# Constant products ahead of an attention, exponentials placed between copies, a last batch in halves, and fewer waits in the front

## The chip, the cores and the metric

One core of a Trainium2 chip. The metric is device time of one execution in microseconds (us), median of several runs. TensorE (PE; its weight loads are PEld), VectorE (DVE), ScalarE (ACT) and GpSimd (POOL) each run their own stream of instructions; SyncE (SP) issues most transfers. The streams meet in semaphores that the kernel sets by hand.

## The reference

For x of 8 batches x 128 tokens x 256 channels:

```python
x = x + mixer(lora(x))          # state space mixer, 32 heads of 64, width 2048
x = x + ffn(attention(x))

# lora: H = x W^T, plus s[i] * (x A[i]^T) B[i]^T for the batch's adapter i
# mixer: z, x, b, c, a_log = split(h W_in^T); decay = exp(-exp(a_log))
#   per head: S_t = S_{t-1} * decay_t + x_t b_t^T ; y_t = S_t c_t + x_t D
#   y = layernorm(y * silu(z)) * gamma + beta ; out = y W_out^T
# attention: 8 query heads, 4 key heads of 32; q, k normalised and rotated,
#   new rows written to a paged cache, softmax over a window of 128 keys, W_o
def _bitlinear(x, w):
    rms = rsqrt(max(mean(w * w), EPS))
    w_quant = clip(round(w * rms), -1, 1) / rms
    scale = 127.0 / max(max(abs(x), axis=-1), EPS)
    x_quant = clip(round(x * scale), -128, 127) / scale
    return einsum('bsd,fd->bsf', x_quant, w_quant)
# ffn: bitlinear 256 -> 1024, gelu, bitlinear 1024 -> 256
```

## The kernel before

Channels or tokens lie on 128 partitions. `bank` is PSUM as eight banks of 512 float32 columns. Large tiles are reused as views of `y_T` (`y_flat`), so the profile calls many of them `y_T`.

**Front** (to about 38 us). SP issues the inputs in one row (L373 to L389): `aT`, `xT`, `wcT`, `bT`, the adapter index, `scal`, then the whole table `con` (identity, eight identities for the scans, a column index for the masks, and narrow columns, among them the adapter number `adapter_of`), and behind it `kvl`, `wa`, `wbc`, `wxz`, `gam`, `woutT`. TensorE forms h0 = lora(x) in two halves of 512 tokens (L1408, L1414, L1419); L1419 needs `xam`, the rank products masked by `amask` (DVE, L879 and L893), and `amask` needs `con`. ACT takes the high part of h0 (`h0hi`, L634), DVE the rest (`low_part`, L903); six products of both (L1426 to L1428) per half give the log decays, ACT makes the decays (L637, L640), SP writes them to memory and reads them back to all partitions (L392, L395). `beta_rows` (L911, L915) sums beta times the rows of `woutT` into `bw`, 16 steps on DVE; five of them stand between the second and third low part, eleven behind the decays. `states` (L1442 to L1445) makes eight products of B and C for the first group of heads, in two banks in turn; each is copied by ACT (`evict`, L648) before its bank is used again. ACT loads its Silu table by a dummy operation ahead of the first copy (L712).

**Mixer** (to about 315 us). Eight groups of four heads in a loop, four pairs of batches each: `products` of B and C (L1462), `gates` and `inputs` (L1477 to L1491), `mix` (L1501, L1510). DVE turns the decays into a matrix by a scan (L966), multiplies it with the products (`gT`, L992) and finishes y (L1004, L1007).

**Norm, QKV, turn** (to about 382 us). Output product L1543, QKV L1581, the queries of the last four batches L1595; DVE sums their squares (`query_sums`, `s_qmsq`, L1155 to L1160), makes the eight masks (L1310), and TensorE then waits for the rows of batch 0 that POOL gathers (L611, `s_kv`).

**Attention and FFN** (rounds n = 0 to 7). In round n, TensorE runs: `scores(n + 1)` (L1652), the FFN output of n - 3 (L1753), the output product of n - 1 (`attention_out`, L1694), the transposes of the probabilities of n in four quarters q (`probabilities`, L1686, banks 5 and 6 in turn), between them `rounded` (L1719, hidden values) and `ffn_input` (L1670), `keys(n + 2)` (L1638), `hidden(n - 1)` (L1705), and the product of probabilities and values (`weighted`, L1737: first the values, then the same weights with ones, which gives the sums). ACT copies the quarters (`probabilities_out`, L833), loads its Gelu table by a dummy (L846), copies keys (L825), takes Gelu of n - 1 (L859), loads the Exp table (L816) and does the eight exponentials of n + 1 (`exps`, L816). DVE quantises (L1295 to L1305), adds masks and takes maxima (`masked`, L1280), and divides by the sums (`weights_out`, L1323 to L1331). A quarter q is transposed once exponentials 2q and 2q + 1 are there and the quarter two before is copied.

**Last batch** (from 463.5 us): `weighted(7)`, `hidden(6)`, `attention_out(7)`, the FFN output of 5, then input, hidden product, Gelu, quantising, eight transposes, a copy (`turned_out`, L1353), the output product and `finished` (L1368) for batch 7, each on its whole width, with the rest of batch 6 between.

## Time and profile before

| | |
|---|---|
| timed runs, median (lowest to highest) | 483.49 us (482.39 to 483.91) |
| profiled execution: its own time, its span | 482.45 us, 480.6 us |
| mean granted TensorE clock | 0.982 |
| busy: PE, DVE, ACT, POOL | 442.9, 347.1, 240.1, 133.6 us |
| chain that ended last, by engine | PE 77%, ACT 10%, DVE 4%, DMA 3%, issue 3% |

Busy times of PE overlap from one matmul to the next, and their ends are modelled. The chain that ended last is followed back from the last instruction, at each step to what released it. In a timeline each row gives the start, the time, engine, line, operation and names, and in brackets how long the engine had been idle and what released it. The granted clock is 1.00 at TensorE's 2.4 GHz and 0.50 at 1.2 GHz.

### The profile page before, as it was taken

Reading aid. Unit: us, or ns where it says so; the run is one execution under the profiler, and the core shown is the slowest. Engines: PE = TensorE matmul, PEld = TensorE weight load, DVE = VectorE, ACT = ScalarE, POOL = GpSimd, SP = SyncE. Lnnn points to the kernel's source line nnn. Section 1 sums busy time; section 2 is a strip of 40 time slices with the busy share of each in tenths; the row PEclk is TensorE's granted clock in tenths of the full one; section 3 lists DMA queues with packets and bytes.
Section 4 is the critical chain, followed back from the end, with each engine's and each line's share of the span. In section 5 each row is a group of like instructions: output and inputs, shape, how many; then the busy total and the mean of one; then the engine's idle time right before and its main releaser. Section 6 shows DMA issues by size and latency. Waiting matters only on the chain.

```text
span 480.6 us, 9563 instructions
## 1 busy us (share of the span) xinstructions
PE 442.9 (92%) x3475; PEld 363.6 (76%) x3482; DVE 347.1 (72%) x719; ACT 240.1 (50%) x447; POOL 133.6 (28%) x146
## 2 busy tenths in 40 slices
PE   6889999999999999999999999999999298888874
PEld 2468979879889889889789788888898265565552
DVE  0777784994985877967958947845556667899866
ACT  1253553454454444534535535323154268999972
POOL 1764721422401503303303100335421475000000
PEclk9999999999999999999999999999999759999999
DMA  7547344243323423432322200811100111000000
GB/s 249 222 74 235 105 132 87 55 120 87 78 97 87 131 67 64 131 87 82 104 98 66 44 1 1 302 51 55 45 11 24 38 34 53 2 12 24 13 13 33
DMA packets 26906, 38.63 MB, mean 80 GB/s; under 512 B 2869, under 2 KB 22841, under 8 KB 26496
## 3 DMA queue, kind: packets, MB, share of 16 engines
q1 hardware_dynamic: 25472, 35.98, 25.1%
q0 software_dynamic: 1408, 2.33, 1.9%
q8 instruction: 14, 0.23, 0.2%
q14 instruction: 12, 0.10, 0.1%
HBM read 36.96 MB, written 2.23 MB: 82 GB/s over the span
## 4 chain that ended last, share of the span: by engine, by line
PE 77%; ACT 10%; DVE 4%; DMA 3%; issue 3%; SPq 1%; POOL 0%; POOLq 0%; DVEq 0%; ACTq 0%
PE bank L1543 12%; PE bank L1462 7%; PE bank L1442 7%; PE bank L1510 7%; PE bank L1444 6%; PE bank L1445 6%; PE bank L1477 4%; PE bank L1491 3%; PE bank L1490 3%; PE bank L1489 3%; PE bank L1478 3%; PE bank L1479 3%; PE bank L1501 3%; ACT nwt L816 3%; PE bank L1686 3%
## 5 line engine op out<-in xcount | busy, mean ns | idle before, releaser
L966 DVE TENSOR_TENSOR_SCAN dec<-dec,con 128x1024 f32<-128x1024 f32 x32 | 76.1, 2379 | 2.7 <-DMA dec<-dec_scratch 2.7
L648 ACT COPY bcT<-bank 128x512 f32<-128x512 f32 x64 | 37.5, 588 | 49.5 <-PE bank L1445 49.5
L1543 PE MATMUL bank<-woutT,y_T 128*128 128x257 f32 x256 | 58.0, 380 | 0.0
L992 DVE TENSOR_TENSOR gT<-bank,dec 128x512 f32<-128x512 f32 x64 | 40.8, 680 | 21.1 <-PE bank L1462 20.9
L685 ACT ACTIVATE sz<-bank 128x512 f32<-128x512 f32 x32 | 19.1, 598 | 73.8 <-PE bank L1479 70.4
L1442 PE MATMUL bank<-h0hi,wbc_hi 128*128 128x512 f32 x128 | 52.5, 410 | 0.6 <-ACT bcT L648 0.6
L1543 PEld LDWEIGHTS bank<-woutT,y_T 128*128 128x128 f32 x256 | 47.8, 190 | 6.4
L1444 PE MATMUL bank<-h0lo,wbc_hi 128*128 128x512 f32 x128 | 50.2, 392 | 0.0
L1445 PE MATMUL bank<-h0hi,wbc_lo 128*128 128x512 f32 x128 | 49.9, 390 | 0.0
L1004 DVE TENSOR_TENSOR ysum<-bank,xd 128x512 f32<-128x512 f32 x32 | 22.1, 690 | 34.0 <-PE bank L1510 24.0
L549 POOL TENSOR_SCALAR woutT<-woutT,gam 128x256 f32<-128x256 f32 x16 | 14.8, 924 | 103.8 <-PE bank L1510 103.8
L1477 PE MATMUL bank<-h0hi,wxz_hi 128*128 128x256 f32 x128 | 39.4, 308 | 0.0
L1462 PE MATMUL bank<-bcT 64*128 64x128 f32 x512 | 37.2, 285 | 0.0
L1489 PE MATMUL bank<-wxz_hi,h0hi 128*128 128x256 f32 x128 | 36.2, 283 | 0.0
L1490 PE MATMUL bank<-wxz_lo,h0hi 128*128 128x256 f32 x128 | 36.2, 283 | 0.0
L1491 PE MATMUL bank<-wxz_hi,h0lo 128*128 128x256 f32 x128 | 36.2, 283 | 0.0
L1479 PE MATMUL bank<-h0hi,wxz_lo 128*128 128x256 f32 x128 | 36.1, 282 | 0.0
L1478 PE MATMUL bank<-h0lo,wxz_hi 128*128 128x256 f32 x128 | 36.1, 282 | 0.0
L1462 PEld LDWEIGHTS bank<-bcT 64*128 64x128 f32 x512 | 31.1, 187 | 6.6 <-issue 5.6
L1510 PE MATMUL bank<-gT,x_sb 128*64 128x128 f32 x512 | 35.0, 279 | 0.1
L1442 PEld LDWEIGHTS bank<-h0hi,wbc_hi 128*128 128x128 f32 x128 | 24.0, 187 | 10.2 <-ACT bcT L648 3.3
L1510 PEld LDWEIGHTS bank<-gT,x_sb 128*64 128x64 f32 x512 | 27.3, 136 | 5.5 <-issue 5.2
(250 smaller groups left out, 1000.2 us busy)
## 6 DMA issues: line engine op xcount, KB each, us to landing
dec<-dec_scratch SPq DMA_DIRECT2D x32, 512.0 KB, 5.2
wbc<-in_wbc SPq DMA_DIRECT2D x8, 512.0 KB, 6.1
wxz<-in_wxz SPq DMA_DIRECT2D x8, 512.0 KB, 3.5
woutT<-in_woutT SPq DMA_DIRECT2D x1, 2080.0 KB, 11.3
nwt<-in_w SPq DMA_DIRECT2D x2, 1024.0 KB, 8.7
x<-in_x SPq DMA_DIRECT2D x2, 512.0 KB, 4.7
newkv_scratch<-kvrow SPq DMA_DIRECT2D x8, 128.0 KB, 1.7
out_x<-y_T SPq DMA_DIRECT2D x8, 128.0 KB, 1.7
```

The costliest lines, as they stand in the source:

```text
L966: nc.vector.tensor_tensor_scan(of, of, eye, 0.0, ALU.mult, ALU.add).then_inc(s_scan, 1)
L1442: nc.tensor.matmul(bank[:, u % 2, :], wbc_hi[:, k, ms], h0hi[:, k, sl], start=k == 0, stop=False)
L1444: nc.tensor.matmul(bank[:, u % 2, :], wbc_hi[:, k, ms], h0lo[:, k, sl], start=False, stop=False)
L1445: last = nc.tensor.matmul(bank[:, u % 2, :], wbc_lo[:, k, ms], h0hi[:, k, sl], start=False, stop=k == KD - 1)
L1462: last = nc.tensor.matmul(bank[:, 2 + 2 * s + e, b * PT + i * T:b * PT + (i + 1) * T], bcT[rows, i, ts], bcT[rows, 2 + i, ts], start=True, ...
L1477: nc.tensor.matmul(to, wxz_hi[:, k, zs], h0hi[:, k, pair], start=k == 0, stop=False)
L1478: nc.tensor.matmul(to, wxz_hi[:, k, zs], h0lo[:, k, pair], start=False, stop=False)
L1489: nc.tensor.matmul(to, h0hi[:, k, ts], wxz_hi[:, k, 0:GW], start=k == 0, stop=False)
L1490: nc.tensor.matmul(to, h0hi[:, k, ts], wxz_lo[:, k, 0:GW], start=False, stop=False)
L1491: last = nc.tensor.matmul(to, h0lo[:, k, ts], wxz_hi[:, k, 0:GW], start=False, stop=k == KD - 1)
L1510: last = nc.tensor.matmul(bank[e * HP:(e + 1) * HP, 6, i * PT + b * T:i * PT + (b + 1) * T], x_sb[:, s, b * GW + h * HP:b * GW + (h + 1) * ...
L1543: last = nc.tensor.matmul(bank[:, 4 + n % 2, 0:DM + 1], y_T[:, c, n * T:(n + 1) * T], woutT[:, c, 0:DM + 1], start=c == 0, stop=c == FT - 1)
```

## The change

Line numbers of the changed kernel differ by 2 to 83; names are the same.

1. `con` is loaded in two pieces, the narrow columns first with a semaphore of their own (`s_col`); `amask` waits for these alone, the scans for the rest. All 16 beta rows stand behind the decays. The first `evict` comes ahead of the Silu dummy.
2. TensorE gets eight products of constants (`awake`) between the last query rows and the keys of batch 0, into bank 0, whose values nothing reads: four of 512 columns, behind each of the four query sums, four of 256, behind masks 1, 3, 5 and 7.
3. ACT loads the Exp table by a dummy ahead of the first keys, and does exponentials 6 and 7 of each batch between the copies of quarters 1 and 2.
4. The last batch: sums ahead of values, the sums in bank 2; the maximum of batch 6 ahead of the attention's quantising; the hidden product, Gelu, maximum, rounding, transposes (banks 4 and 0) and their copies (ACT and DVE) in two halves, and the output product of batch 6 around the transposes of 7.

```diff
@@ sync
-            sp.dma_start(con[:], d["con"]).then_inc(s_con, 16)
+            sp.dma_start(con[:, C_INV:], d["con"][:, C_INV:]).then_inc(s_col, 16)
+            sp.dma_start(con[:, 0:C_INV], d["con"][:, 0:C_INV]).then_inc(s_con, 16)
@@ scalar
-            nc.scalar.activation(std[:, 0:1], ones[:, 0:1], ACT.Silu)
             for u in range(8):
                 evict(0, 0, u)
+                if u == 0:
+                    nc.scalar.activation(std[:, 0:1], ones[:, 0:1], ACT.Silu)
...
+            nc.scalar.activation(std[:, 0:1], ones[:, 0:1], ACT.Exp)
             keys_out(0)
             keys_out(1)
-            exps(0)
+            exps(0, 0, 6)
             for n in range(B + 1):
                 if n < B:
-                    probabilities_out(n, 0, 4)
+                    probabilities_out(n, 0, 2)
+                    exps(n, 6, 8)
+                    probabilities_out(n, 2, 4)
...
+                    else:
+                        for c in range(2):
+                            act.wait_ge(s_h, m + 1 + c)
+                            nc.scalar.activation(hid[:, m % 2, c * 512:(c + 1) * 512], bank[:, 5 + c, :],
+                                                 ACT.Gelu, scale=back[:, 0, m:m + 1]).then_inc(s_gelu, 1)
                 if n + 1 < B:
-                    exps(n + 1)
+                    exps(n + 1, 0, 6)
...
+            act.wait_ge(s_gt, B)
+            act.wait_ge(s_f, B - 2)
+            nc.scalar.activation(gqT[:, 1, 0:512], bank[:, 4, 0:256].bitcast(F16), ACT.Identity, bias=magic[:, 2:3]).then_inc(s_gte, 1)
@@ vector
-            dve.wait_ge(s_con, 16)
+            dve.wait_ge(s_col, 16)
...
             low_part(0)
             low_part(1)
-            beta_rows(0, 5)
             low_part(2)
             low_part(3)
...
-            beta_rows(5, FT)
+            beta_rows(0, FT)
...
+            dve.wait_ge(s_con, 16)
             scans(0, 0, 0, 3)
...
+            hidden_maximum(B - 2)
             attention_quantised(B - 1)
-            hidden_quantised(B - 2)
+            hidden_scaled(B - 2)
             finished(B - 3)
-            hidden_quantised(B - 1)
+            hidden_halves(B - 1)
+            dve.wait_ge(s_gt, B + 1)
+            dve.wait_ge(s_f, B - 2)
+            nc.vector.tensor_scalar(gqT[:, 1, 512:1024], bank[:, 0, 0:256].bitcast(F16), HALF_MAGIC, None, ALU.subtract).then_inc(s_gtl, 1)
             finished(B - 2)
-            turned_out(B - 1)
             finished(B - 1)
@@ tensor
+            def awake(cols):
+
+                nc.tensor.matmul(bank[:, 0, 0:cols], ident, con[:, 0:cols], start=True, stop=True)
+
+            for m in range(QL, B):
+                pe.wait_ge(s_qmsq, m - QL + 1)
+                awake(512)
+            for n in (1, 3, 5, 7):
+                pe.wait_ge(s_mask, n)
+                awake(256)
...
-                for to in range(2):
+                for to in range(2) if n < B - 1 else (1, 0):
...
             rounded(B - 2)
-            ffn_output(B - 2)
-            rounded(B - 1)
+            ffn_output(B - 2, 0, FFT // 2)
+            rounded_half(B - 1, 0)
+            rounded_half(B - 1, 1)
+            ffn_output(B - 2, FFT // 2, FFT)
             ffn_output(B - 1)
```

How the streams stand at three places. First ACT, from the first key copies to the copies of round 1 (`nwt` are the scores, `kq` the keys, `y_T` the transposed probabilities); before:

```order
L825 COPY kq<-bank 128x256 [waits s_kt] x2
L816 ACT_TABLE_LOAD
L816 ACTIVATE nwt<-nwt,nb 128x256 [waits s_nb]
L816 ACTIVATE nwt<-nwt,nb 128x256 x3
L816 ACTIVATE nwt<-nwt,nb 128x256 [waits s_nb]
L816 ACTIVATE nwt<-nwt,nb 128x256 x3
L833 COPY y_T<-bank 128x512 [waits s_pt] x4
L825 COPY kq<-bank 128x512 [waits s_sc,s_kt]
L816 ACTIVATE nwt<-nwt,nb 128x256 [waits s_nb]
L816 ACTIVATE nwt<-nwt,nb 128x256 x7
L833 COPY y_T<-bank 128x512 [waits s_pt] x4
```

and with the change:

```order
L843 ACT_TABLE_LOAD
L843 ACTIVATE std<-ones 128x1
L829 COPY kq<-bank 128x256 [waits s_kt] x2
L820 ACTIVATE nwt<-nwt,nb 128x256 [waits s_nb]
L820 ACTIVATE nwt<-nwt,nb 128x256 x3
L820 ACTIVATE nwt<-nwt,nb 128x256 [waits s_nb]
L820 ACTIVATE nwt<-nwt,nb 128x256
L837 COPY y_T<-bank 128x512 [waits s_pt] x2
L820 ACTIVATE nwt<-nwt,nb 128x256 x2
L837 COPY y_T<-bank 128x512 [waits s_pt] x2
L829 COPY kq<-bank 128x512 [waits s_sc,s_kt]
```

The table load stands ahead of the key copies, and two exponentials stand between the second and third copy of a round; no other table load is added.

Second DVE in the front, from the mask of adapters to the scans, before (of the address steps the first and last stand):

```order
L893 TENSOR_TENSOR y_T<-bank,amask 128x512
L903 TENSOR_TENSOR h0lo<-bank,h0hi 128x512 x2
L911 TENSOR_SCALAR bw<-woutT,gam 128x256
L915 SCALAR_TENSOR_TENSOR bw<-woutT,gam,bw 128x256 x4
L903 TENSOR_TENSOR h0lo<-bank,h0hi 128x512 x2
L931 TENSOR_SCALAR kvs<-kvl 128x8
...
L956 CAST offf<-offi 128x16
L958 MEMSET y_T 32x8
L915 SCALAR_TENSOR_TENSOR bw<-woutT,gam,bw 128x256 x11
L966 SCALAR_TENSOR_TENSOR dec<-dec,con 128x1024 x3
```

and with the change:

```order
L909 TENSOR_TENSOR y_T<-bank,amask 128x512
L919 TENSOR_TENSOR h0lo<-bank,h0hi 128x512 x4
L946 TENSOR_SCALAR kvs<-kvl 128x8
...
L971 CAST offf<-offi 128x16
L973 MEMSET y_T 32x8
L927 TENSOR_SCALAR bw<-woutT,gam 128x256
L931 SCALAR_TENSOR_TENSOR bw<-woutT,gam,bw 128x256 x15
L981 SCALAR_TENSOR_TENSOR dec<-dec,con 128x1024 x3
```

The five rows have left the low parts of h0 and stand, with the other eleven, between the decays and the first scans.

Third DVE in the last batch, from the last division to the end, with the change (`amax` of `bank` is the attention's maximum, `amax` and `ahalf` of `y_T` those of hidden values):

```order
L1347 TENSOR_TENSOR y_T<-bank,y_T 128x256
L1379 TENSOR_REDUCE amax<-y_T 128x1
L1311 TENSOR_REDUCE amax<-bank 128x1
...
L1386 TENSOR_SCALAR y_T<-y_T,qscale 128x1024
L1424 SCALAR_TENSOR_TENSOR y_T<-bank,back,x 128x256
L1392 TENSOR_REDUCE ahalf<-y_T 128x1 x2
L1395 TENSOR_TENSOR amax<-ahalf 128x1
...
L1401 TENSOR_SCALAR y_T<-y_T,qscale 128x512 x2
L1453 TENSOR_SCALAR y_T<-bank 128x512
L1424 SCALAR_TENSOR_TENSOR y_T<-bank,back,x 128x256 x2
```

The maximum of batch 6 (L1379) has moved ahead of the attention's (L1311), and batch 7 has its maximum, rounding and copy in halves.

## Rows read from the trace of the kernel before

**Rows 1.** Timelines, 0 to 33 us: start us, us, engine line op, idle before.
```profile
11.34 0.19 PEld L1414 LDWEIGHTS bank<-y_T 128*128 128x128 f32 x1 [0.24 <-issue]
...
11.54 0.29 DVE L879 TENSOR_SCALAR amask<-adf,con,scal 128x8 f32<-128x8 f32 x1 [2.20 <-DMA con<-in_con]
...
13.29 1.95 PE L1419 MATMUL bank<-y_T 128*128 128x512 f32 x4 [0.93 <-DVE y_T L893]
...
19.98 4.01 DVE L915 SCALAR_TENSOR_TENSOR bw<-woutT,gam,bw 128x256 f32<-128x256 f32 x4
...
25.25 0.50 PE L1426 MATMUL bank<-h0hi,wa_hi 128*128 128x512 f32 x1 [1.74 <-DVE h0lo L903]
...
28.22 1.28 ACT L712 ACT_TABLE_LOAD   x1
...
30.24 0.50 PE L1442 MATMUL bank<-h0hi,wbc_hi 128*128 128x512 f32 x1 [0.56 <-ACT bcT L648]
```

**Rows 2.** Timelines of 382 to 402 us (the turn, rounds 0 and 1).
```profile
382.75 0.45 PE L1638 MATMUL bank<-con,kv_old 128*128 128x128 f32 x1 [8.21 <-DMA kv_new<-newkv_scratch,wini]
...
383.87 2.09 PE L1652 MATMUL bank<-kq 32*128 32x256 f32 x16 [0.46 <-ACT kq L825]
...
387.00 1.28 ACT L816 ACT_TABLE_LOAD   x1
...
391.19 3.82 PE L1686 MATMUL bank<-con,nwt 128*128 128x128 f32 x16
...
395.04 0.59 ACT L833 COPY y_T<-bank 128x512 f32<-128x512 f32 x1 [0.27 <-PE bank L1686]
...
397.55 1.15 PE L1652 MATMUL bank<-kq 32*128 32x256 f32 x16
...
400.97 0.59 ACT L833 COPY y_T<-bank 128x512 f32<-128x512 f32 x1 [1.52 <-PE bank L1686]
```

**Rows 3.** Windows: stretch, its us, busy us of five engines, granted clock, DMA.
```profile
374.80:378.20 3.40, 0.00 (x0) 0.00 (x0) 3.16 (x15) 1.17 (x6) 0.00 (x0) 1.00 0.13 45
391.80:395.20 3.40, 3.40 (x17) 2.98 (x16) 2.07 (x13) 1.92 (x4) 3.08 (x4) 0.50 0.17 37
421.07:431.11 10.04, 8.64 (x97) 6.24 (x96) 9.17 (x35) 9.65 (x18) 0.00 (x0) 1.00 0.05 15
472.20:475.60 3.40, 1.78 (x19) 1.26 (x20) 2.85 (x7) 1.76 (x2) 0.00 (x0) 1.00 0.12 39
```

**Rows 4.** Timelines of PE and ACT in a steady round.
```profile
430.14 1.04 PE L1686 MATMUL bank<-con,nwt 128*128 128x128 f32 x8
...
431.11 1.04 ACT L833 COPY y_T<-bank 128x512 f32<-128x512 f32 x2
...
432.48 1.14 ACT L833 COPY y_T<-bank 128x512 f32<-128x512 f32 x2 [0.33 <-PE bank L1686]
```

**Rows 5.** Timeline of DVE, and chain that ended last, first group.
```profile
35.80 2.29 DVE L966 TENSOR_TENSOR_SCAN dec<-dec,con 128x1024 f32<-128x1024 f32 x1 [1.81 <-DMA dec<-dec_scratch]
...
43.52 2.48 DVE L992 TENSOR_TENSOR gT<-bank,dec 128x512 f32<-128x512 f32 x4
...
47.44 1.02 PE bank L1510 x16
```

**Rows 6.** Timelines of ACT, PE and DVE, last batch.
```profile
466.54 1.11 ACT L859 ACTIVATE y_T<-bank,back 128x1024 f32<-128x1024 f32 x1 [1.54 <-PE bank L1705]
...
467.22 1.13 PE L1694 MATMUL bank<-woT,y_T 128*128 128x256 f32 x4 [0.78 <-DVE y_T L1331]
...
468.39 0.42 DVE L1295 TENSOR_REDUCE amax<-bank 128x1 f32<-128x256 f32 x1 [1.22 <-PE bank L1694]
...
472.97 1.22 DVE L1295 TENSOR_REDUCE amax<-y_T 128x1 f32<-128x1024 f32 x1 [0.44 <-ACT y_T L859]
...
474.67 0.75 DVE L1305 TENSOR_SCALAR y_T<-y_T,qscale 128x1024 f32<-128x1024 f32 x1
...
476.13 0.69 DVE L1353 TENSOR_SCALAR y_T<-bank 128x1024 bf16<-128x1024 f16 x1 [0.32 <-PE bank L1719]
```

111 lines of the change are left out of this document (79 added, 32 removed).

## The prediction, made before the changed kernel ran

> **What bounds the kernel now.** I read the page first for the engines' shares, then the timeline of the first 48 us, the windows around the place where the clock falls, and the timelines of the attention and of its last batch. One profiled execution spans 480.6 us and took 482.45 us; the sum below is made against that time, which lies 1.04 us under the median of the three timed runs (483.49). From about 40 us to 374 us TensorE runs without a gap that the change could close, so only three stretches matter: the front, the turn to the attention, and the rounds with the last batch.
>
> In the front the reader is to see two chains. The mask of adapters waits 2.20 us for the whole constant table, and the second product of the first half waits for it: TensorE's last load ahead of it starts at 11.34, the next matmul at 13.29. Later four sums of beta rows, 4.01 us on VectorE, stand ahead of the low parts of h0, and TensorE waits 1.74 us for those; then the copy of the first states waits behind a table load of 1.28 us, and TensorE resumes only at 30.24 [rows 1].
>
> At the turn TensorE has nothing for 8.21 us [rows 2]. In 374.80 to 378.20 it does nothing and is still granted its full clock; at 391.80 to 395.20 it is busy throughout at 0.50, which is its level of 1.2 GHz [rows 3].
>
> In the steady rounds ScalarE is busy 9.65 of 10.04 us and VectorE 9.17 [rows 3]. ScalarE's one wait there is 0.33 us, between the second and third copy of probabilities [rows 4].
>
> **Front: minus 4.0 us.** With the adapter columns loaded by themselves, ahead of the table, the mask can start shortly after the index cast that the same queue feeds. It needs to come only 1.5 us earlier than 11.54 for TensorE to run on without a gap, at 11.34 plus one spacing of 0.43 (a load of 0.19 and 0.24 between loads): 11.8 instead of 13.3, so 1.5 us. If the piece lands late the gain is anything down to nothing. Everything of the second half moves with it. Taking the five beta rows away lets the low parts follow their high parts at once, 20.4 to 21.9, instead of behind the sums, which end at 24.0; the second half of the alog products starts at 22.0 instead of 25.25: minus 3.3 in all. The states follow. Their first copy now stands ahead of the Silu load, at 25.0, so it's out before TensorE asks for it; the load and its dummy (1.3 and 0.2 us) run at 25.5 to 27.0 while TensorE computes the second and third product, and the second copy ends at 27.6, when the fourth wants its bank. TensorE therefore resumes the third product at 26.3 instead of 30.24: minus 4.0 [rows 1].
>
> Against that, VectorE now has all sixteen beta rows between the decays and the scans. At 0.5 us each from 25.0 they end at 33. The decays' transfers start 3.3 us earlier, so the first scan, which waited 1.81 us for its transfer until 35.80, can have its data at 32.5. The gT products, 43.52 before, come at 40.2, and the first mix, 47.44 before, at 43.4: it needs the first pair, ready at 41.5. Nothing waits [rows 5]. The cover is 1.9 us; beta rows of 1.0 us, as the four beside POOL's tensor work [rows 1], would use it up and cost about 5 us more. I take 0.5, because POOL issues only gathers there. On SP's queue the loads behind the table go out one issue later; each of them is needed long after it lands, so that costs nothing.
>
> From the Trainium skill, "ScalarE: Activation LUTs", section "What ACT_TABLE_LOAD costs": a switch to another set costs a load of 1283 ns and a drain of about 1380 ns. By that estimate the second copy would come 1.4 us later and the front would give 3.1, not 4.0. The trace disagrees: load, dummy and copy fit exactly between 28.22 and 30.24 [rows 1], so the sum goes by the row.
>
> **Turn and round 0: minus 3.4 us.** Four products of 512 columns wait for the four query sums, four of 256 for the masks; they use only constants and go to a bank whose reader is done. At the full clock a 512-column one is two passes of 0.43 us [rows 1], so 0.85 us, four of them 3.4, the small ones 1.7. They fill roughly 376.3 to 382.3 and end before the rows of batch 0 arrive at 382.75; at 1.2 GHz they would take 10 us and end some 4 us too late. If they hold the clock, transposes and scores of batch 0 take 0.4 + 1.15 instead of 0.7 + 2.09 us, and the scores are out 1.3 us earlier [rows 2]. The Exp table, loaded at 387.00 before, is then loaded in ScalarE's idle time ahead, so the exponentials start at 386.7, when the second key copy ends (its transfer does not move), instead of 388.3. The scores of batch 1 end near 388.6 instead of 391.2; 16 transposes need 1.8 us instead of 3.82. ScalarE is now the chain: six exponentials of 0.41 to 389.2, two copies, two exponentials, two copies: 392.2. The last copy ended at 395.63 [rows 2]. Hence minus 3.4. The bounds are minus 0 (the clock not held) and minus 4.4 (no wait of ScalarE left).
>
> **Rounds 1 to 7: plus 0.7 us.** In round 1 ScalarE waited 1.52 us for TensorE's first transposes [rows 2]. There the two exponentials of 0.41 us, moved behind the second copy, leave idle time and enter the chain: plus 0.8, less the wait of 0.3 that they fill: plus 0.5. In a steady round they also free ScalarE 0.8 us earlier, but the first transposes end at 430.6, against a first copy at 431.11 [rows 4]. So copies start 0.5 earlier, and the inserted pair gives it back: zero. I name what is late next: TensorE, behind VectorE's division of the attention output. Bounds are minus 0.33 (the wait gone) and plus 0.5 (as round 1) for each of five rounds, minus 1.7 and plus 2.5; I take zero, by the nearer row of the same round. Round 7 has no key copy, ScalarE was almost late by as much as TensorE, and the pair costs plus 0.2.
>
> **Last batch: minus 0.9 us.** Sums of weights now come first, so VectorE's division is ready 1.0 us earlier; TensorE reaches the output product at 466.5, when the hidden products before it end, instead of 467.22 (wait 0.78): minus 0.7. But the maximum of batch 6, 1.21 us, now stands ahead of the quantising on VectorE. Its input is ready at 467.65 (466.54 + 1.11), so it ends at 468.9 and the quantising starts there, not at 468.39: plus 0.5, and the minus 0.7 is lost. From there the halves shorten the chain: the first Gelu half starts before the second product and only 0.6 of the 1.22 us maximum lies behind the last half (minus 0.6, plus 0.2 for joining them); only half of the 0.75 us rounding is ahead of the first transposes (minus 0.35); copies of 0.69 us are split over two engines, and half the last product can begin before the second lands (minus 0.7). Together minus 1.45, with the plus 0.5 minus 0.95 [rows 6]. If the halves' fixed costs eat it, it's zero.
>
> **Sum**: 4.0 + 3.4 - 0.7 + 0.95 = 7.65 us. From 482.45 that is 474.8, from the median 475.8. I predict 475.6.
>
> **Rivals.**
> 1. The products do not hold the clock, so that the change doesn't do what it says. For: there are pauses between them, and behind them come scores on 32 rows each, under which the clock stayed low before. Against: in 472.20 to 475.60 TensorE pauses too, and its clock is full throughout [rows 3]. Then round 0 gains nothing, and the sum is 4.0 + 0.25 = 4.3: 478.2 to 479.2. The Trainium skill, "TensorE: Matmul & The Clock Gate", Part 1, has the throttled clock as the default and activity as what releases it; it leaves both cases open here.
> 2. The front gives less, by a late column piece or slow beta rows beside other traffic. Losing 1.5 to 3 of the 4.0: 477.1 to 478.6.
> 3. Slower: the clock is not held, and the pair of exponentials breaks the run of 16 transposes in 391.19 to 395.0 [rows 2] behind which the clock rose. It then stays at 1.2 GHz into rounds 1 and 2. A round has 8.64 us of TensorE in 10.04 [rows 3]; scores take 2.09 at half against 1.15 at full [rows 2], 1.8 times, so such a round takes about 15.6 us, 5.5 more. Two make 11 less the 4.3 of rival 1: 489. It is slower than before as soon as one such round passes. Against: after the pair, eight transposes and 32 products for the weights follow densely.
>
> **Chances.** Forecast 0.72; rival 1 0.12; rival 2 0.10; rival 3 0.04; 0.02 for two shortfalls together, near no change. A measurement of this kernel tells 0.3% (1.45 us) from nothing. Faster: 0.72 + 0.12 + 0.10, less 0.01 for mixed cases: 0.93; same 0.03; slower 0.04. The range takes in rival 1 and the rounds' lower bound with a part of round 0's: 473.4 to 479.2.
>
> **What would show it.** Right: the first mix near 43.4 instead of 47.44; granted clock 1.00 in every window from 370 to the end; mean clock 1.00; no table load between the key copies and the first exponentials; the last copy of round 0 about 7.4 us earlier in the trace; rounds still 10.0 us, now with ScalarE's wait ahead of the first copy; in round 1 that wait over 2 us; from the last round's last copy to the end 1 us less. The forecast is wrong if the clock reads 0.50 anywhere behind 374, if the first mix waits for VectorE, or if a round takes under 9.8 or over 10.3 us.

## The result, and the profile after

The changed kernel took 481.28 us (median of 15 runs, 479.08 to 482.31) against 483.62 for the kernel before on the same chip (15 runs, 481.82 to 484.62): ratio 0.9942, 95% interval 0.9928 to 0.9957. It is faster by half a per cent, a third of the 7.65 us forecast, and lies outside the range. The profiled execution spans 478.7 us against 480.6; mean granted clock 0.989 against 0.982.

The times of the change fall in two groups, and the mean clock of each execution nearly tells them apart: the four at 0.996 take 479.08 to 479.66 us, of the other eleven (0.986 to 0.991) one takes 479.41 and ten 480.34 to 482.31. The kernel before shows the same in weaker form (0.975 to 0.986). Where the clock falls differs from run to run. So in what follows single traces are compared stage by stage, and medians only within about 1 us. The Trainium skill, "TensorE: Matmul & The Clock Gate", Part 1, says that the count of slow matmuls varies from run to run of one kernel by the gate's phase at its start. The falls here lie in the middle of the kernel, of which that sentence does not speak; the mean clocks show that they too differ from run to run, and no run here shows a phase.

Front, TensorE and VectorE, then ScalarE, of the kernel after (start us, us, engine line op, idle before); they answer to [rows 1, 5]:

```profile
10.28 0.29 DVE L895 TENSOR_SCALAR amask<-adf,con,scal 128x8 f32<-128x8 f32 x1 [0.72 <-DMA con<-in_con]
12.03 1.96 PE L1478 MATMUL bank<-y_T 128*128 128x512 f32 x4 [0.46 <-DVE y_T L909]
...
22.26 0.50 PE L1485 MATMUL bank<-h0hi,wa_hi 128*128 128x512 f32 x1
...
25.64 7.91 DVE L931 SCALAR_TENSOR_TENSOR bw<-woutT,gam,bw 128x256 f32<-128x256 f32 x15
...
38.95 2.29 DVE L981 TENSOR_TENSOR_SCAN dec<-dec,con 128x1024 f32<-128x1024 f32 x1 [0.37 <-DMA dec<-dec_scratch]
...
43.79 1.09 PE L1569 MATMUL bank<-gT,x_sb 128*64 128x128 f32 x16
```

```profile
25.40 0.59 ACT L650 COPY bcT<-bank 128x512 f32<-128x512 f32 x1 [0.19 <-PE bank L1504]
26.00 1.28 ACT L717 ACT_TABLE_LOAD   x1
27.30 0.20 ACT L717 ACTIVATE std<-ones 128x1 f32<-128x1 f32 x1
27.41 1.24 ACT L650 COPY bcT<-bank 128x512 f32<-128x512 f32 x2
```

The reader is to see that the waits of the front shrank about as planned: the second half of the alog products (those that give the log decays) starts at 22.26 instead of 25.25, the table load lies beside TensorE's products, the beta rows take 0.53 us each. The first mix is at 43.79, from 47.37 in the same view (47.44 in that of the chain), and everything up to the last query row is 3.6 us earlier.

The turn and round 0, TensorE of the kernel after; it answers to [rows 2]:

```profile
370.54 0.40 PE L1654 MATMUL bank<-wqkv_hi,x1l 128*128 128x256 f32 x2
372.76 7.12 PE L1688 MATMUL bank<-con 128*128 128x512 f32 x16 [1.82 <-DVE msq L1176]
379.72 0.27 PE L1708 MATMUL bank<-con,kv_old 128*128 128x128 f32 x1
...
380.57 1.15 PE L1722 MATMUL bank<-kq 32*128 32x256 f32 x16 [0.46 <-ACT kq L829]
...
382.77 4.24 PE L1722 MATMUL bank<-kq 32*128 32x256 f32 x16 [0.69 <-DVE mx L1296]
386.94 2.97 PE L1756 MATMUL bank<-con,nwt 128*128 128x128 f32 x12
390.39 0.66 PE L1756 MATMUL bank<-con,nwt 128*128 128x128 f32 x4 [0.48 <-ACT nwt L820]
```

Windows of the same (stretch, its us, busy PE, PEld, DVE, ACT, POOL, granted clock, DMA), answering to [rows 3]; the last is a steady round:

```profile
373.00:376.40 3.40, 3.40 (x5) 1.41 (x5) 2.98 (x14) 1.84 (x6) 1.28 (x2) 0.51 0.11 39
376.40:379.90 3.50, 3.50 (x14) 2.18 (x12) 1.92 (x8) 0.76 (x2) 2.87 (x4) 0.98 0.17 43
379.90:383.30 3.40, 2.25 (x22) 1.22 (x20) 1.45 (x8) 0.74 (x2) 3.24 (x5) 1.00 0.13 39
383.30:386.70 3.40, 3.40 (x15) 2.25 (x14) 3.27 (x19) 2.50 (x6) 2.24 (x4) 0.51 0.16 44
386.70:390.10 3.40, 3.21 (x13) 2.28 (x12) 2.92 (x17) 1.74 (x4) 2.92 (x4) 0.50 0.04 10
420.59:431.00 10.41, 8.95 (x94) 6.19 (x94) 9.04 (x35) 9.70 (x17) 0.00 (x0) 1.00 0.04 12
```

In this execution the clock fell twice: just after the constant products had begun, and again in the scores of batch 1, with most transposes at half behind them. These scores took 4.24 us, about as before:

```profile
387.24 4.02 PE L1652 MATMUL bank<-kq 32*128 32x256 f32 x16 [0.66 <-DVE mx L1280]
```

Only the end of the constant products, the scores of batch 0 and the keys of both batches got the full clock. The round is 10.41 us where it was 10.04.

A steady round on ScalarE, after; it answers to [rows 4]:

```profile
424.90 2.50 ACT L820 ACTIVATE nwt<-nwt,nb 128x256 f32<-128x256 f32 x6
427.78 1.07 ACT L837 COPY y_T<-bank 128x512 f32<-128x512 f32 x2 [0.38 <-PE bank L1756]
428.74 0.92 ACT L820 ACTIVATE nwt<-nwt,nb 128x256 f32<-128x256 f32 x2
429.55 0.58 ACT L837 COPY y_T<-bank 128x512 f32<-128x512 f32 x1
430.41 0.59 ACT L837 COPY y_T<-bank 128x512 f32<-128x512 f32 x1 [0.27 <-PE bank L1756]
431.01 1.28 ACT L853 ACT_TABLE_LOAD   x1
```

The four copies of a round are counted 0 to 3 from here on, as the quarters are. The old wait between copies 1 and 2 is filled, but the last copy has a new one of 0.27 us.

Where the 1.90 us between the two spans come from, by the end of each round's last copy (trace before minus trace after: 3.57 behind the front, 3.95 behind round 0, 3.28 behind round 1, 3.41 behind round 2, 1.89 behind round 6, 1.27 behind round 7, 1.90 at the end):

| stage | predicted | in the traces |
|---|---|---|
| front | -4.0 | -3.57 |
| turn and round 0 | -3.4 | -0.38 |
| round 1 | +0.5 | +0.67 |
| rounds 2 to 6 | 0 | +1.39 |
| round 7 | +0.2 | +0.62 |
| last batch | -0.95 | -0.63 |
| sum | -7.65 | -1.90 |

Two stages carry the error: round 0 (3.0 us too much) and the rounds (2.0 too little).

### The profile page after: what moved, and what is told of

Same layout as the page of the kernel before. It is cut to its first block, busy times and chain, and to the rows that moved or that the text cites. A ratio compares the mean times of both kernels' runs of the same rounds, so it can differ in the third digit from the quotient of the medians.

```text
span 478.7 us, 9617 instructions
## 1 busy us (share of the span) xinstructions
PE 449.8 (94%) x3498; PEld 365.5 (76%) x3498; DVE 343.3 (72%) x722; ACT 241.0 (50%) x450; POOL 134.6 (28%) x146
## 4 chain that ended last, share of the span: by engine, by line
PE 86%; DVE 4%; ACT 4%; issue 3%; DMA 1%; SPq 1%; POOL 0%; DVEq 0%; ACTq 0%
PE bank L1602 12%; PE bank L1521 7%; PE bank L1501 7%; PE bank L1569 7%; PE bank L1503 6%; PE bank L1504 6%; PE bank L1536 5%; PE bank L1550 3%; PE bank L1549 3%; PE bank L1548 3%; PE bank L1537 3%; PE bank L1538 3%; PE bank L1818 3%; PE bank L1560 3%; PE bank L1756 2%
```

## The experiments

Each expectation holds two or three theories, A to C, that the run was to tell apart. All medians stand against the kernel before on the same chip, in the same set: 483.41 (e1 to e4), 483.20 (e5 to e8), 483.42 (e9 to e12), 483.31 (e13 to e16).

### Each part by itself

**Front alone** (e3 and e12), in the kernel before:

```diff
-            sp.dma_start(con[:], d["con"]).then_inc(s_con, 16)
+            sp.dma_start(con[:, C_INV:], d["con"][:, C_INV:]).then_inc(s_col, 16)
+            sp.dma_start(con[:, 0:C_INV], d["con"][:, 0:C_INV]).then_inc(s_con, 16)
...
-            beta_rows(0, 5)
...
-            beta_rows(5, FT)
+            beta_rows(0, FT)
```

(and the waits that go with it, and the first copy of states ahead of the Silu dummy.)

> The kernel before with the four edits of the front alone. Theory A (the front gives all of its 3.57 us to the end, since TensorE is the chain up to the turn): 3.4 to 3.7 us under before, the last query row and the last copy of round 0 each 3.6 earlier, rounds 10.04. Theory B (the transfer that the keys of batch 0 wait for does not move fully with the front): the turn gives back 0.5 or more, 2.6 to 3.1 under before.

> The kernel before with the front alone, once more: its first set had four executions and came out at 5.3 us under before, more than the 3.57 us that the front moved in the traces. Theory A (the front gives 3.6, and the rest of the first set was where its clock happened to fall): the median of both sets together lies 3.4 to 4.4 under before. Theory B (the front shifts where the clock falls, in every execution, to a place that costs less): 5.0 to 5.6 again.

Measured: 478.13 us, 5.3 under before (ratio 0.9886, 0.9871 to 0.9902), then 478.89, 4.5 under (0.9899, 0.9880 to 0.9918). The nine executions of both sets have a median of 478.42, 5.0 under. In the profiled execution of the second set every round's last copy is 3.54 us earlier than before; rounds are 10.04. The profile of the first set is only 2.9 us earlier at the last query row and 3.0 at the last copy of round 0; what it lacks is lost ahead of the turn (its first mix is at 44.40), so the turn gives nothing back. So in a trace the front gives what it has to the end, and theory B of the first is out. Over all profiles, the last query row starts at 370.20 to 371.27 us in the thirteen with the new front and at 374.11 to 374.55 in four of the five with the old one, 3.5 between the means. The medians say more, 1 us or so, nearer to theory B of the second: the executions here have clocks of 0.981 to 0.986, those of the kernel before 0.975 to 0.986, with medians of 484.99 us at 0.975, 482.94 at 0.982 and 482.26 at 0.986. That the front moves the fall to a cheaper place is a reading of these clocks and not tested by itself. One profile offers another reason: in the fifth with the old front (e13, next) the clock also falls in the front.

**Turn alone** (e13), the eight constant products and the Exp preload in the kernel before:

```diff
+            for m in range(QL, B):
+                pe.wait_ge(s_qmsq, m - QL + 1)
+                awake(512)
...
+            nc.scalar.activation(std[:, 0:1], ones[:, 0:1], ACT.Exp)
             keys_out(0)
```

> The kernel before with the eight constant products and the Exp preload alone. Theory A (they hold the clock only up to the scores of batch 0, and in part of the executions not even that, so that the last copy of round 0 comes 0.4 to 2.5 us earlier): 1.0 to 2.2 us under before, clock 0.986 to 0.996, never 1.00. Theory B (as predicted, alone they hold the clock through round 0): 3.0 us or more under before.

Measured: 481.00 us, 2.3 under before (0.9945, 0.9924 to 0.9965); clocks 0.989 to 0.996, never 1.00. In its profile the clock at the turn stays at 1.00 up to 386.8 and falls in the scores of batch 1 all the same. Theory A, a little more than its 2.2.

This profile, the slowest execution of its set (482.50), shows a fall in the front too, in the third of 40 equal slices:

```profile
PEclk9989999999999999999999999999999979999999
```

TensorE had waited 1.98 us there for the low part of h0 (to 25.67), and 0.4 us later, from 26.1 to 29.5, it ran at 0.50. The first mix came at 48.72 and the last query row at 375.50, 1.4 us later than before; from there to the last copy of round 0 it is 20.17 us, against 21.49 before, so the turn gave 1.3 here. The front's edits take this wait away, and none of the thirteen profiles with them has such a fall. Executions of the kernel before that fall there would be slower by about as much, which would fit its five at 0.975; how many do so no run shows.

**Pair alone** (e14), in the kernel before:

```diff
-                    probabilities_out(n, 0, 4)
+                    probabilities_out(n, 0, 2)
+                    exps(n, 6, 8)
+                    probabilities_out(n, 2, 4)
...
-                    exps(n + 1)
+                    exps(n + 1, 0, 6)
```

> The kernel before with the pair of exponentials between the second and third copy alone. Theory A (max of 7.19 and 7.53 less what is moved, plus 2.51, plus what is moved, with one wait of 0.27 left: 0.38 us a round in four rounds, 0.6 to 0.7 in rounds 1 and 7): 2.5 to 3.3 us slower than before, 485.9 to 486.7, steady rounds 10.4 us. Theory B (the pair costs this only behind a round 0 at the full clock): under 1.5 us slower.

Measured: 487.06 us, 3.75 slower than before (1.0076, 1.0049 to 1.0103), more than theory A's 3.3. Its steady rounds are 10.40 to 10.46 us, and show the same two waits as the change:

```profile
434.30 1.07 ACT L834 COPY y_T<-bank 128x512 f32<-128x512 f32 x2 [0.38 <-PE bank L1689]
...
436.92 0.58 ACT L834 COPY y_T<-bank 128x512 f32<-128x512 f32 x1 [0.27 <-PE bank L1689]
```

What lies beyond theory A is in round 1. Before, the clock was back at full at 395.2, before round 0 had ended (395.63). Here the last four transposes of round 0 wait for exponential 7, round 0 ends at 396.62, and the clock is back only at 399.8:

```profile
393.60:397.00 3.40, 2.92 (x16) 2.17 (x18) 0.55 (x3) 2.40 (x6) 3.15 (x4) 0.50 0.20 48
397.00:400.40 3.40, 3.40 (x36) 1.48 (x32) 0.15 (x1) 2.87 (x7) 2.54 (x3) 0.59 0.22 63
```

Round 1 takes 10.12 us, against 7.87 before and 8.54 in the change, where its clock is full. In all six profiles without the pair and without products the clock is back no later than 0.5 us behind the end of round 0; in the two with the pair and without products, this one and e1's, it is 3.2 and 2.0 us behind. That is the mechanism of rival 3, the pair letting 1.2 GHz reach into round 1, at 1.6 us instead of its 5.5 a round. Theory B, that the pair costs only behind a round 0 at the full clock, is out.

**Last batch alone** (e8), in the kernel before (sums first, the two maxima in new order, halves; as in the change's diff):

> The kernel before with the edits of the last batch alone. In the change the time from the end of the last copy of probabilities to the end went from 17.1 to 16.5 us. Theory A (that is the edits' own worth): 16.4 to 16.6 us from that copy to the end, everything ahead of it as before, 0.5 to 0.7 us under before. Theory B (part of it was lost to the pair, which let exponentials, Gelu and hidden products of the last round start later): 15.9 to 16.2 us there, 1.0 to 1.3 under before.

Measured: 483.78 us (1.0016, 0.9997 to 1.0034): no gain. Neither theory: 17.05 us from the last copy to the end, as long as before. The windows tell why:

```profile
466.20:469.60 3.40, 2.75 (x19) 1.72 (x16) 1.98 (x4) 1.11 (x1) 0.00 (x0) 1.00 0.00 0
469.60:473.00 3.40, 1.43 (x5) 0.55 (x6) 2.67 (x11) 0.48 (x2) 0.00 (x0) 0.81 0.02 5
473.00:476.40 3.40, 2.19 (x14) 1.25 (x12) 2.44 (x8) 2.48 (x3) 0.00 (x0) 0.69 0.12 39
```

The clock fell inside the last batch, and the hidden product took 1.89 instead of 1.04 us. This execution has the highest mean clock of the ten (0.979, as four others; five have 0.972 to 0.975 and take 484.32 us or more). Looking back, of nine profiles with the new last batch (and no fillers in it) four show 16.45 to 16.47 us with the clock at full, and five show it fallen, at 17.05 to 18.09; five profiles with the old one (before and four experiments) never show it fallen, at 17.10 to 17.15.

### The change with one part taken out or moved

**Without the products** (e1; the two loops over `awake` removed):

> The change without its eight constant products; everything else stays. The whole change took 2.3 us off. Theory A (the products bought only a clock at full for the keys and scores of batch 0, and were themselves late because the clock had fallen under them): without them keys(0) start on their transfer's arrival, 0.5 us earlier, scores of batch 0 take 2.1 instead of 1.15 us, and transposes again run at half; total 0 to 1 us slower than the change, so 1.3 to 2.3 us under before. Theory B (the products also disturb something, as the two groups of times of the change, 479.4 and 481.7, suggest): without them the times fall in one group and the kernel is 0 to 1 us faster than the change, 2.3 to 3.3 under before.

Measured: 483.47 us (0.9985, 0.9967 to 1.0002), 2.2 slower than the change; clocks 0.973 to 0.982, times still 479.9 to 483.9. Theory B is out; the products are worth more than theory A gave them. Even held for part of the way, the clock was worth its products. As in e14, half the clock reaches into round 1 (to 394.4, where round 0 ended at 392.37), and that round takes 9.56 us instead of 8.54.

**Without the pair** (e2; all eight exponentials ahead of four copies):

> The change with all eight exponentials of a batch in one run again ahead of the four copies; products, front, preload and last batch stay. Theory A (the pair of exponentials between the second and third copy puts exponential, four transposes and copy in line at the end of each round and costs 0.4 us a round, and 0.6 in rounds 1 and 7): rounds 3 to 6 are 10.04 us again instead of 10.42, round 1 and round 7 as before, total 2.4 to 2.8 us faster than the change, 4.7 to 5.2 under before. Theory B (the longer rounds come from the changed phase of the engines or from transfers, not from the pair): rounds stay near 10.4 us and the total within 0.5 us of the change.

Measured: 476.92 us, 6.5 under before (0.9876, 0.9856 to 0.9895) and 4.4 under the change; at equal clock (0.996) 476.38 against 479.40, 3.0 less. Rounds are 10.04 again. Theory A for the mechanism, with more than its 2.8 us in the median, and the largest single correction.

**Without both** (e5; front, preload and last batch stay):

> The change without the pair of exponentials and without the constant products: front, Exp preload and last batch stay. The same without the pair but with products took 476.9 us. Theory A (the products hold the clock in part of the executions and save 2 us beside everything else, as they did with the pair): 478.7 to 479.5 us, clock 0.973 to 0.982, clock at half from about 375 to 391. Theory B (the 2.2 us that the products were worth came only together with the pair, whose chain runs at TensorE's speed in round 0): 476.5 to 477.5 us.

Measured: 478.44 us (0.9896, 0.9872 to 0.9920), clocks 0.979 to 0.982: between the theories' numbers, and by the clock theory A. The products are worth 1.5 us here, 2.2 with the pair, where they also keep round 1 from starting at half. The median is that of the front alone (478.42), and from the last query row to the last copy of round 0 the profile takes 21.49 us, as before: at half the clock the Exp preload gives nothing, since TensorE's transposes are the chain there.

**The pair behind the first copy** (e7):

```diff
-                    probabilities_out(n, 0, 2)
+                    probabilities_out(n, 0, 1)
                     exps(n, 6, 8)
-                    probabilities_out(n, 2, 4)
+                    probabilities_out(n, 1, 4)
```

> The change with the pair of exponentials one copy earlier, between the first and second copy of a round; nothing else differs. Theory A (the loss of the rounds is the line exponential 7, four transposes, copy 3, each waiting for the one before): exponential 7 is now out one copy earlier, the transposes of the last quarter run beside copy 2, the two waits of 0.27 and 0.45 us are gone; steady rounds 10.0 to 10.15 us instead of 10.42, total 1.2 to 1.8 us faster than the change, 479.5 to 480.1. Theory B (any 0.82 us between the first and last copy lengthens the round because copies start no earlier): rounds 10.3 to 10.45, total within 0.5 us of the change's 481.3.

Measured: 480.21 us (0.9934, 0.9913 to 0.9955), rounds 10.46. I had expected theory A, and it fell:

```profile
438.11 0.59 ACT L837 COPY y_T<-bank 128x512 f32<-128x512 f32 x1 [0.37 <-PE bank L1756]
438.60 0.91 ACT L820 ACTIVATE nwt<-nwt,nb 128x256 f32<-128x256 f32 x2
439.41 1.06 ACT L837 COPY y_T<-bank 128x512 f32<-128x512 f32 x2
440.79 0.59 ACT L837 COPY y_T<-bank 128x512 f32<-128x512 f32 x1 [0.32 <-PE bank L1756]
```

Exponential 7 is now early, but the transposes of the last quarter wait for copy 1 to free their bank (TensorE: 0.49 us, released by the copy), and copy 1 is late by the pair. At equal clock (0.996) the two executions, 479.67 and 479.90, are no faster than the change's, so this is theory B. Wherever the pair stands between copies, the last copy waits again.

**One exponential in place of two** (e11; `exps(n, 7, 8)`, and 0 to 7 ahead):

> The change with one exponential (the last) between the second and third copy in place of two. From the rounds of before and after: the first copy comes 7.53 us behind the last one before it when ScalarE has all its work ahead, and cannot come sooner than 7.19, where TensorE's transposes are ready; from there four copies with one wait take 2.51, and what is put between them is added. Theory A (so a round is the larger of 7.19 and 7.53 less what is moved, plus 2.51, plus what is moved): one exponential of 0.41 gives 7.19 + 2.92 = 10.11 us a round, against 10.04 with none and 10.42 with two; total 2.0 to 2.6 us faster than the change, 478.7 to 479.3. Theory B (only a chain exponential 7, transposes, copy 3 counts, which one exponential forms as well): 10.25 or more a round, total under 1 us faster than the change.

Measured: 478.30 us (0.9887, 0.9866 to 0.9907), 3.0 under the change; rounds 10.01 to 10.06, a little under theory A's 10.11:

```profile
425.64 1.07 ACT L837 COPY y_T<-bank 128x512 f32<-128x512 f32 x2
426.60 0.52 ACT L820 ACTIVATE nwt<-nwt,nb 128x256 f32<-128x256 f32 x1
427.04 0.59 ACT L837 COPY y_T<-bank 128x512 f32<-128x512 f32 x1
427.87 0.59 ACT L837 COPY y_T<-bank 128x512 f32<-128x512 f32 x1 [0.25 <-PE bank L1756]
```

One exponential fills the old wait of 0.33 and brings the new one of 0.25: first copy to end 2.82 us (2.51 before), start 7.19 us behind the last copy (7.53 before). It closes the count: with two, 7.19 + 2.51 - 0.33 + 0.81 + 0.27 = 10.45 (measured 10.41 to 10.45), with one 7.19 + 2.51 - 0.33 + 0.41 + 0.25 = 10.03. The limit of 7.19 is TensorE's own chain from the last copy to the first transposes.

### Can the clock be held?

**Dense products** (e4; nine of 512 columns behind the last query row, no waits; pair kept):

```diff
-            for m in range(QL, B):
-                pe.wait_ge(s_qmsq, m - QL + 1)
+            for k in range(9):
                 awake(512)
-            for n in (1, 3, 5, 7):
-                pe.wait_ge(s_mask, n)
-                awake(256)
```

> The change with nine products of 512 columns back to back behind the last query row, without any wait, in place of the eight that waited for sums and masks. Theory A (the clock fell at 373.07 because TensorE had been idle from 370.94 to 372.76): with no pause it stays at full to 378.6 us and beyond, but falls within scores of batch 0 and keys of batch 1, where TensorE is again partly idle, and transposes of batch 0 are at half as in the change; total within 0.5 us of the change or up to 0.6 faster, since keys(0) are not late. Theory B (dense products up to the keys carry the clock through round 0): granted clock 1.00 in every window behind 370, last copy of round 0 3 us earlier, total 3 us faster than the change, 5.3 under before. Theory C (the clock falls under dense products too): nine products end near 383 and the total is 3 us slower than the change.

Measured: 480.44 us (0.9944, 0.9922 to 0.9965). Clocks 0.988 to 0.996; the profile shows 1.00 to 383.4, then 0.81 and 0.68 in the next two windows. Theory A for the time, but the fall comes later than it said, within the scores of batch 1; C is out, B too.

**Fillers in round 0** (e6; no pair; dense products; 128-column constant products, two behind `keys(0)`, three behind `keys(1)` and three behind `scores(1)`, into bank 5, with waits until that bank is free):

> The kernel without the pair, with nine dense products of 512 columns behind the last query row, and small constant products (128 columns) in TensorE's three short waits of round 0: two behind keys(0), three behind keys(1), three behind scores of batch 1, into bank 5. In the kernels so far the clock fell a second time near 384.5, behind the stretch of 380.0 to 383.4 in which TensorE was busy 1.9 to 2.0 of 3.4 us. Theory A (that thin stretch is why it fell): filled, the clock stays at 1.00 in all windows behind 370, mean 1.00, times fall in one group, 475.0 to 476.0 us. Theory B (products on 32 rows, the scores, do not count for the clock however closely they follow): it still falls within scores of batch 1, clock 0.986 to 0.996, 476.3 to 478.7 us as without the fillers. Theory C (fillers delay scores by more than they give): over 479.

Measured: 475.61 us (0.9846, 0.9823 to 0.9870). Three of five executions hold the clock throughout (1.00) at 475.52 to 475.61; two (0.993) take 476.69 and 478.11, and the profiled one still falls within the scores of batch 1. So both theories in part: filling the waits makes the fall rarer, not impossible. Whether products on 32 rows carry the clock less well than full ones is not shown: no run puts full ones in their place.

**Last batch with fillers** (e9; the kernel before, the new last batch, nine constant products in its waits):

```diff
             ffn_output(B - 3)
+            late(4, 256)
             ffn_input(B - 1)
+            late(1, 256)
             hidden(B - 1)
             rounded(B - 2)
+            late(3, 256)
             ffn_output(B - 2, 0, FFT // 2)
+            late(1, 128)
```

> The kernel before with the edits of the last batch, and constant products of 256 columns (the last one of 128) in four waits of TensorE there, into bank 3: four behind the output product of batch 5, one behind the input transposes, three behind the transposes of batch 6, one ahead of those of batch 7. Without them the edits alone gave no gain (483.8 against 483.2), their last batch was busy 0.68 of 2 us at its thinnest, and the clock fell there in the profiled run. Theory A (the edits are worth 0.65 us at the full clock, and thin TensorE's work so that the clock falls in part of the executions, which takes it back): with the waits filled the clock is 1.00 from the last round to the end, last copy to end 16.4 to 16.6 us, 0.5 to 0.8 us under before, 482.4 to 482.8. Theory B (where the clock falls there has nothing to do with the waits): it still falls in half the executions or more, 483.2 to 484.5.

Measured: 482.93 us (0.9991, 0.9978 to 1.0004), last copy to end 16.47, clock 1.00 to the end in the profile. The median lies between the two theories' ranges, the clock is theory A's. Against e8 the median is 0.85 lower, and its eleven clocks are 0.979 to 0.986 where e8's ten are 0.972 to 0.979; against before it is 0.5 lower, of which the interval doesn't exclude zero. All four profiles with such fillers show the last batch at the full clock:

```profile
468.20:471.60 3.40, 3.15 (x20) 1.81 (x19) 2.65 (x11) 0.94 (x2) 0.00 (x0) 1.00 0.00 0
471.60:475.00 3.40, 3.15 (x27) 2.26 (x25) 2.70 (x8) 2.02 (x4) 0.00 (x0) 1.00 0.12 39
```

**Fillers everywhere** (e10; the two together, two more fillers behind the scores of batch 0, and one behind each of the first four scores of batch 1):

> The kernel of dense products and fillers without the pair, with two more fillers behind scores of batch 0, one behind each of the first four scores of batch 1, and the nine products in the last batch. Theory A (the clock falls where TensorE's work is thin for a stretch, wherever a run's phase puts it): clock 1.00 in all executions, times in one group, 475.0 to 475.8 us, 7.6 to 8.2 under before. Theory B (scores on 32 rows let it fall whatever stands between them): part of the executions at 0.993 and 476.5 to 478.5 as without the additions. If the fillers in the scores cost more than they keep, all executions are over 476.

Measured: 479.23 us (0.9914, 0.9896 to 0.9932), clock 0.996 to 1.00, profile 1.00 throughout, and yet 3.6 slower than e6. The last sentence of the expectation held, by two costs. The scores of batch 1 became a slow alternation:

```profile
383.26 0.66 PE L1721 MATMUL bank<-kq 32*128 32x256 f32 x2
383.86 0.49 PE L1694 MATMUL bank<-con 128*128 128x128 f32 x2
```

Two passes take about as long here as eight at the end of the same scores (0.71), and from the last query row to the last copy of round 0 it is 20.8 us, 2.2 more than in e15 below at the same clock. And from the start of VectorE's last operation (473.62) to the end it is 3.98 us, in all others 2.6 to 2.8; the queues of 470 to 479 us show a packet that e6 doesn't have, and that falls between 474.5 and 475:

```profile
q8 instruction: 1, 0.02, 1.0%
```

The packet alone isn't the cause: e8 has one of the same size between 472.5 and 473, some 8 us ahead of its end, and ends as the others do. Whether a packet so late as in e10 delays the end was not tested.

**Lean fillers** (e15; fewer and wider: 256 behind `keys(0)`, 256 and 128 behind `keys(1)` and `scores(1)`, none inside scores; six products in the last batch), and the same without round 0's (e16):

> Without the pair; nine dense products; fewer and wider fillers in TensorE's waits of round 0 (one of 256 columns behind keys(0); 256 and 128 behind keys(1) and behind scores of batch 1; none within the scores) and in the last batch (six products in place of nine). In the kernel with fillers everywhere the scores of batch 1, with a filler behind each of the first four, took 4.85 us in place of 1.15, which ate what the clock gave, and a transfer of code appeared at 475 and the end came 1.3 us later. Theory A (without those two costs all executions hold the clock and the last batch takes 16.47 us): 475.0 to 476.0 us, clock 0.996 to 1.00. Theory B (the number of TensorE's instructions brings the code transfer at the end again): 476.3 to 477.5.

> The same without the fillers of round 0: nine dense products, six products in the last batch, no pair. Theory A (round 0 lets the clock fall once behind the scores in all or most executions, 0.993 to 0.996): 476.0 to 477.5 us, 0.5 to 1.5 slower than with round 0's fillers. Theory B (fillers in round 0 give nothing beside the dense products): the same time as with them, within 0.3 us.

Measured: 475.57 us with round 0's fillers (0.9845, 0.9819 to 0.9871; 474.87 to 475.89 in four executions at 0.999 to 1.00, one at 0.993 with 477.78), 476.40 without (0.9855, 0.9832 to 0.9878; all 0.993 to 0.996). Theory A both times by the medians and the clocks; the two intervals overlap. The end is 2.7 us behind the start of the last operation again. This is the best version, with e6 (475.61): 7.7 us under before, 5.7 under the change. Its round 0 at the full clock:

```profile
383.43 3.30 ACT L820 ACTIVATE nwt<-nwt,nb 128x256 f32<-128x256 f32 x8 [0.48 <-DVE nb L1300]
387.27 1.07 ACT L837 COPY y_T<-bank 128x512 f32<-128x512 f32 x2 [0.54 <-PE bank L1761]
388.66 1.08 ACT L837 COPY y_T<-bank 128x512 f32<-128x512 f32 x2 [0.32 <-PE bank L1761]
```

```profile
380.00:383.40 3.40, 2.85 (x26) 1.81 (x27) 1.64 (x10) 0.74 (x2) 3.23 (x6) 1.00 0.13 39
383.40:386.80 3.40, 3.21 (x22) 1.99 (x22) 3.37 (x18) 3.30 (x8) 2.98 (x4) 1.00 0.13 33
386.80:390.20 3.40, 2.83 (x28) 2.19 (x30) 2.55 (x15) 2.61 (x6) 2.93 (x4) 1.00 0.09 25
```

## Why the prediction was wrong, step by step

**Front, -4.0.** Right in mechanism, 0.4 too much: -3.57. The second half of the alog products came at 22.26, not 22.0, and the mask's product waited 0.46 us still; the copy order, the table load beside TensorE and the beta rows (7.91 us for fifteen) came as worked out. Later scans waited 0.54 and 0.37 us for transfers and delayed nothing. From load (26.00) over dummy (27.30) to copy (27.41) there is again no room for a drain as the Trainium skill has it ("ScalarE: Activation LUTs", "What ACT_TABLE_LOAD costs"); the fourth product starts at 28.03, as soon as the second copy ends, so a drain of that length would have cost the front some 1.4 us (an estimate from the figure of that section). The prediction's 3.1 for this case does not follow from its own numbers: 4.0 less 1.4 is 2.6. Rival 2 is out.

**Turn and round 0, -3.4.** The step "if they hold the clock" failed, and with it the term. That was rival 1, given 0.12. The clock can fall at two places: at the start of the products, which wait for the first query sum 1.8 us behind the last query row, and within the scores of batch 1, as in all seven profiles with constant products and no fillers behind them in round 0 (and in e6 even with fillers). The second place was in my hands: the prediction saw "scores on 32 rows each, under which the clock stayed low before" and outweighed it by one row of the last batch where TensorE paused at full clock [rows 3]; e8 showed later that the clock can fall in the last batch too. I filled TensorE's pause up to the keys of batch 0 and did not ask what the thin stretch behind them would do. The trace gave -0.38. The executions at 0.996 are some 2 us faster than the others; the profile of e4, with the pair and one fall, gains 1.5 us between the last query row and the last copy of round 0. The part alone gave 2.3 in the median. The size was also off: with the clock at full throughout (e15, without the pair) this stretch takes 18.58 us against 21.49 before, so the turn and round 0 give 2.9. I started the exponentials when the second key copy ends; they wait for VectorE's masks and maxima of batch 0 (`nb`), 0.48 us beyond it; and without the pair eight, not six, stand ahead of the copies.

**Rounds 1 to 7, +0.7.** The step that failed is "So copies start 0.5 earlier, and the inserted pair gives it back: zero". Copies start only 0.34 earlier (7.19 against 7.53), since the transposes are ready then; and the pair, which fills the 0.33 us wait, makes exponential 7 release the last quarter's transposes, so that a wait of 0.27 appears ahead of the last copy: +0.4 in each round from 3 to 6 (round 2 took 9.92 us) where the bound went to +0.5, and I took zero. I had written that VectorE's division would be late next, and had not followed what is queued behind the pair on TensorE. In round 1 the same gave +0.67 for +0.5. In the trace the rounds lost 2.7 us; the pair costs 3.0 at equal clock (e2), and 3.75 in the median by itself (e14), where it also holds back the clock.

**Last batch, -0.95.** -0.63 in the trace: the order was right, one size wrong. The hidden maximum started at 466.41 with the attention's maximum behind it, as foreseen, 0.4 later from the last copy on where 0.5 was taken. Up to the first rounding the chain is 0.6 shorter where 0.4 was forecast, the rounding gives 0.3 of 0.35, but the split copies and the last product only 0.2 of 0.7: from the first transposes to VectorE's last operation it is 2.26 us, from 2.49. What the prediction missed besides is that the clock falls in the new last batch in part of the executions, which costs 0.6 to 1.6 us. That the better chain causes this, by leaving TensorE thinner, is supported by the fillers (full clock in four profiles of four, against four of nine without) and not proven. In the median the edits alone gave nothing.

**Sum.** The parts measured alone, -5.0, -2.3, +3.75 and +0.6, add to -3.0; together they gave -2.3. Rival 3 had the right place (the pair, slower) and, for the change, the wrong mechanism: behind round 0 the change ran at full clock, and the pair lengthens its rounds there. Where the products are missing (e14, e1) its mechanism did appear, for 2 to 3 us of round 1 and not for two rounds. The signs that I had named turned up both faults at once: 0.50 behind 374, and rounds of over 10.3 us.

**What stays open**: what exactly lets the clock fall under scores on 32 rows while TensorE is busy, and whether the front's extra 1 us in the medians is the clock's doing, at the turn or by the fall in the front that e13's profile shows; a run with the front delayed by a small constant, and more profiles of the kernel before, would tell.

## What to carry to other kernels

Work moved into a wait must not hold up what ends the next wait: before moving operations on one engine, list who is released by the last of them, and add the wait that this creates; a quarter's transposes can be held by their input or by their bank, and both gave the same 0.3 us. If a clock is to be held by filler work, look at every thin stretch up to the next dense one: products up to the keys alone held it in none of six executions (e4), with fillers in the waits behind them in seven of ten. A shortened chain can make TensorE thinner, so look at the clock there too. Compare executions of equal mean clock, or stage by stage, before giving a microsecond to an edit.

## What the runs showed that I had not expected

- The clock fell 2.1 us behind the last query row's products in one execution of the change, though constant products had begun, and not at all there in the profile of e2, with the same products.
- Some 1.7 us of constant products in the waits of round 0 held the clock in seven of ten executions (e6, e15), against none of four without them (e16).
- Full-height products of 128 columns alternating with two passes on 32 rows made the scores of batch 1 take 4.85 us (383.26 to 388.11), where scores take 1.15 in a steady round, and these 2.7 with VectorE's waits in e15 (383.20 to 385.94).
- A code transfer of 0.02 MB near 475 us came with 1.3 us more between the last operation and the end in e10, whose program has 9,714 instructions; the others, of 9,666 or fewer, end without the delay, e8 too, which has such a transfer 8 us ahead of its end. The Trainium skill, "Runtime: NRT & Kernel Launch", section "Instruction fetch mechanics", says that an engine's code comes in blocks of 16 KiB and that crossing a boundary is mostly hidden; here the packet's size agrees, and e8's cost nothing that its end shows. That the transfer causes the delay in e10 was not tested by itself.
